# Third network, layers 1 to 3: the first weights multiplied while the blocks are turned, in front of the sums

### What does this kernel compute?

```python
# L2: h is 3125 x 128, edges src -> dst
for i in range(4):
    agg = jax.ops.segment_sum(h[src], dst, num_segments=n)
    z = agg + h
    z = jax.nn.relu(z @ W1[i] + b1[i]) @ W2[i] + b2[i]
    mean = jnp.mean(z, axis=0)
    var = jnp.var(z, axis=0)
    z = (z - mean) * jax.lax.rsqrt(var + BN_EPS) * gamma[i] + beta[i]
    h = jax.nn.relu(z)
```

### Which lines change?

In layers 1 to 3 the product with W1 is no longer made on the sums. W1 of the next layer is scaled by a power that keeps its result within 16 bits (from a bound on the layer's output, worked out during the layer by two small products and a few VectorE operations) and is then the moving matrix of the matmul that turns a block, in place of the identity. The sums then are those of h @ W1, and relu reads them from PSUM and undoes the scale. Layer 0 stays as it was. `outputs` moves from tile 11 to tile 6 of the next span. Before, gamma and beta carried the scale; now they are used as they are. W1 of a layer is loaded one layer earlier.

```diff
             def turn_block(l, b):
 ...
+                if b == 0:
+                    e.wait_ge(s_front, 2 * l + 2)
                 j, n = BLOCKS[b]
                 for m in range(n):
-                    mm = e.transpose(turned_block(b)[:, m, :], zc_of(j + m), IDF[:, :])
+                    mm = e.matmul(turned_block(b)[:, m, :], zc_of(j + m), in_front(l + 1), start=True, stop=True)
                 mm.then_inc(s_bn["tr"], 1)
```

```diff
                     for c in range(NC):
                         n = base + c + 1
                         done(E2["agg"], n)
-                        done(E2["d1"], n - 1)
-                        e.activation(first_of(STW, c), first_of(AG[c % 2], c), ACT.Copy, scale=CF)\
-                         .then_inc(E2["red"], 1)
-                        done(E2["d1"], n)
-                        done(E2["d2"], n - 1)
-                        settle()
-                        e.activation(first_of(HID, c), first_of(P1, c), ACT.Relu, bias=bias2(Q_B1, l))\
-                         .then_inc(E2["rg"], 1)
+                        if l == 0:
...
+                        else:
+                            done(E2["d2"], n - 1)
+                            e.activation(first_of(HID, c), first_of(AG[c % 2], c), ACT.Relu, bias=bias2(Q_B1, l),
+                                         scale=UNDO[:, l:l + 1]).then_inc(E2["rg"], 1)
```

```diff
-                e.wait_ge(s_wt, (l + 1) * 32)
+                e.wait_ge(s_wt, weights_landed(l))
                 for c in range(1, NC):
                     def before(t):
-                        if t == 5:
+                        if t == 5 and l == 0:
                             hidden(c - 1)
-                        if t == 11 and c < NC - 1:
+                        if t == (11 if l == 0 else 6) and c < NC - 1:
                             outputs(c - 1)
+                        if (c, t) == (3, 2) and l < LAYERS - 1:
+                            front_bound(l)
...
                 outputs(NC - 2)
-                hidden(NC - 1)
+                if l == 0:
+                    hidden(NC - 1)
                 outputs(NC - 1)
```

```diff
+            def front_weights(l, c):
+
+                if l == LAYERS - 1:
+                    return
+                w, (size, rows, inv) = in_front(l + 1), spare(l + 1)
+                if c == 1:
+                    e.wait_ge(s_wt, front_landed(l + 1))
+                    absolute(e, line, size, w)
+                    line(e.tensor_copy(rows, BOUND[:, l:l + 1].broadcast_to([P, P])))
+                    line.sync()
+                    e.sem_inc(s_front, 1)
+                if c == 3:
+                    e.wait_ge(s_bound, l + 1)
+                    line(e.tensor_scalar(inv, bound_at(l)[:, 0:P], 1 / TOP, 1e-30, ALU.mult, ALU.max))
+                    line(e.tensor_scalar(UNDO[:, l + 1:l + 2], bound_at(l)[:, P:P + 1], 1 / TOP, 1e-30, ALU.mult, ALU.max))
+                    line.sync()
+                    line(e.reciprocal(size, inv))
+                    line.sync()
+                    line(e.tensor_tensor(w, w, size, ALU.mult))
+                    line.sync()
+                    e.sem_inc(s_front, 1)
+
+            def front_bound(l):
+                (size, rows, _), to = spare(l + 1), bound_at(l)
+                e.wait_ge(s_front, 2 * l + 1)
+                e.matmul(to[:, 0:P], rows, size, start=True, stop=True)
+                e.matmul(to[:, P:P + 1], size, BOUND[:, l:l + 1], start=True, stop=True).then_inc(s_bound, 1)
```

More of the change, by code:

```diff
@@ L327, in build @@
         s_add = sem("s_add")
-        s_bline = sem("s_bline")
-        s_goh, s_gox, s_gline, s_glo, s_gpool = (sem("s_g" + n) for n in ("oh", "ox", "line", "lo", "pool"))
+        s_goh, s_gox, s_gline, s_glo = (sem("s_g" + n) for n in ("oh", "ox", "line", "lo"))
         s_lox, s_lom, s_lod, s_loc = (sem("s_lo" + n) for n in "xmdc")
@@ L344, in build @@
         s_wt = sem("s_wt")
+        s_front, s_bound = sem("s_front"), sem("s_bound")
         s_kept, s_turned = sem("s_kept"), [sem(f"s_turned{k}") for k in range(2)]
@@ L644, in program @@
             bad = e.value_load(FL[0:1, 0:1], min_val=0, max_val=1)
+            first = line if dve or pool else None
             line = Line(e, s_dve1 if dve else s_act1)
-            part_a, part_b = quick_build(role, e, line)
+            part_a, part_b = quick_build(role, e, line, first)
             with e.If(bad == 0):
@@ L657, in program @@
             with e.Else():
-                general_build(role, e)
+                general_build(role, e, first)
                 line.n = 0
@@ L721, in first_norm, with quick_build @@
             return statistics, moment, moments_told, scale, low, root, high
-        def quick_build(role, e, after):
+        def quick_build(role, e, after, line):
             statistics, moment, moments_told, scale, low, root, high = first_norm(e, XS)
@@ L731, in quick_build @@
             if role == "dve":
-                line = Line(e, s_bline)
                 regs = [e.alloc_register(f"vb{k}") for k in range(8)]
@@ L997, in quick_build, with general_build @@
             return part_a, part_b
-        def general_build(role, e):
+        def general_build(role, e, line):
             KV = GW * NT
@@ L1004, in general_build @@
                 e.wait_ge(s_rowc, KR + 13)
-                line = Line(e, s_gpool)
                 line(e.iota(iota_g, [[1, KV]], base=0, channel_multiplier=0))
@@ L1727, in layers, with in_front, weights_landed, front_landed @@
                     sum_tiles(E1, HP, c, (acc, acc), False, 1, before_of(c))
+            def in_front(l):
+                return WL1[:, 1, :] if l % 2 else WB[:, 0:P]
+            def weights_landed(l):
+                return 16 * min(3 + 2 * l, 2 * LAYERS)
+            def front_landed(l):
+                return 16 * (1 + 2 * l)
             def columns(t, p0, p1):
@@ L1818, in layer_weights @@
                     done(s_bn["w"], l)
-                    e.dma_start(WB[:, 0:P], a["L2_gnn_W1"][l]).then_inc(s_wt, 16)
+                    if l == 0:
+                        e.dma_start(WB[:, 0:P], a["L2_gnn_W1"][0]).then_inc(s_wt, 16)
                     e.dma_start(WB[:, P:2 * P], a["L2_gnn_W2"][l]).then_inc(s_wt, 16)
+                    if 0 < l < LAYERS - 1:
+                        e.dma_start(in_front(l + 1), a["L2_gnn_W1"][l + 1]).then_inc(s_wt, 16)
                 def rows_out(v, x):
@@ L1839, in layers @@
                 done(E1b["red"], NC)
+                done(E1["d2"], NC)
+                e.dma_start(in_front(1), a["L2_gnn_W1"][1]).then_inc(s_wt, 16)
                 row_piece(di_d, 0)
@@ L1860, in layers @@
                 rows_out(s1_d, DEG)
-            GAMMA, GAMMA_NEG, BETA = (NBI[:, k * LAYERS:(k + 1) * LAYERS] for k in range(3))
+            GAMMA, GAMMA_NEG, BETA = B_L2[:, Q_GA, :], NBI[:, 0:LAYERS], B_L2[:, Q_BE, :]
+            BOUND, UNDO = SDV[:, 0:LAYERS], RS[:, 0:LAYERS]
             def bias2(q, l):
@@ L1882, in layers @@
                                             in1=RS[:, 0:LAYERS], op0=ALU.mult, op1=ALU.add))
[L1883 to L1891, removed]
                 line.sync()
@@ L1959, in hop_weights, with spare, bound_at @@
                     line.sync()
+            def spare(l):
+                return (ABSW, BB[:, :], INV[:, :]) if l == 1 else tuple(STW[:, k * P:(k + 1) * P] for k in range(3))
+            def bound_at(l):
+                return P1 if l else TP
+            def front_weights(l, c):
[23 more added lines that the diff above has]
+                e.matmul(to[:, P:P + 1], size, BOUND[:, l:l + 1], start=True, stop=True).then_inc(s_bound, 1)
             def hop_bound():
@@ L2021, in layer2 @@
                             results(c)
+                            front_weights(l, c)
                             row_sums(l, c)
@@ L2024, in layer2 @@
                     line(e.tensor_tensor(BNM[:, 0:1], BNM[:, 0:1], bias2(Q_B2, l), ALU.add))
-                    if not last:
-                        line(e.tensor_copy(CF, SDV[:, l:l + 1]))
                     line.sync()
@@ L2053, in layer2 @@
                         done(E2["agg"], n)
-                        done(E2["d1"], n - 1)
-                        e.activation(first_of(STW, c), first_of(AG[c % 2], c), ACT.Copy, scale=CF)\
-                         .then_inc(E2["red"], 1)
-                        done(E2["d1"], n)
-                        done(E2["d2"], n - 1)
-                        settle()
-                        e.activation(first_of(HID, c), first_of(P1, c), ACT.Relu, bias=bias2(Q_B1, l))\
-                         .then_inc(E2["rg"], 1)
+                        if l == 0:
+                            done(E2["d1"], n - 1)
+                            e.activation(first_of(STW, c), first_of(AG[c % 2], c), ACT.Copy, scale=CF)\
+                             .then_inc(E2["red"], 1)
+                            done(E2["d1"], n)
+                            done(E2["d2"], n - 1)
```

(12 more changed lines are left out.)

### What does the profiler show before the change?

How to read it: one execution, slowest core, us unless ns; L and a number is a source line. 1 busy time by engine, 2 the same in 40 slices (tenths; PEclk the granted TensorE clock), 3 DMA queues, 4 the chain that set the end, 5 groups by cost and what they waited for, 6 DMA issues and landing times.

```text
span 1205.1 us, 19321 instructions
## 1 busy us (share of the span) xinstructions
PE 1126.8 (94%) x6308; PEld 655.3 (54%) x6308; DVE 667.1 (55%) x1974; ACT 455.0 (38%) x1351; POOL 10.9 (1%) x36
## 2 busy tenths in 40 slices
PE   3788899999999999999998998997899999999997
PEld 3566666665555554545445545445555556544644
DVE  7999899995562235464355445365554325632211
ACT  4669988986661112201211212103521214811100
POOL 1000000000000000000000000000000000000000
PEclk9997999999999999999899999999899999999999
DMA  2100000002001022434124133399921314500001
GB/s 76 25 2 1 2 2 10 2 2 50 7 11 26 25 51 62 103 65 95 32 61 88 27 85 64 71 257 194 223 69 69 89 35 107 129 25 26 16 22 31
DMA packets 208276, 70.32 MB, mean 58 GB/s; under 512 B 180949, under 2 KB 207284, under 8 KB 208174
## 3 DMA queue, kind: packets, MB, share of 16 engines
q1 hardware_dynamic: 124702, 42.31, 15.8%
q10 hardware_dynamic: 83152, 25.52, 9.5%
q0 software_dynamic: 320, 1.22, 0.3%
HBM read 20.71 MB, written 28.26 MB: 41 GB/s over the span
## 4 chain that ended last, share of the span: by engine, by line
PE 81%; DVE 8%; DMA 4%; ACT 3%; issue 3%; ACTq 1%; DVEq 0%; SPq 0%
PE PS L1224 51%; PE PS L928 8%; PE PS L2681 4%; PE PS L917 2%; PE PS L1601 2%; DMA di_d<-SM 2%; PE PS L893 2%; PE PS L2131 2%; PE PS L2137 2%; DVE HPb L792 2%; ACT ADJ L964 1%; PE PS L1719 1%; DVE HPb L789 1%; PE PS L2169 1%; DMA s_d<-SM 1%
## 5 line engine op out<-in xcount | busy, mean ns | idle before, releaser
L1224 PE MATMUL PS<-ADJ,HPb 125*128 125x500 bf16 (+2 forms) x2250 | 448.1, 355 | 0.0
L1224 PEld LDWEIGHTS PS<-ADJ,HPb 125*128 125x128 f16 x2250 | 219.5, 98 | 223.7 <-issue 32.6
L964 ACT CAST ADJ<-PS 126x72 f32 (+7 forms) x784 | 193.3, 315 | 44.3 <-PE PS L928 15.1
L1224 PE MATMUL PS<-ADJ,Zf 125*128 125x500 bf16 (+2 forms) x1050 | 202.1, 352 | 0.0
L928 PE MATMUL PS<-HPb 128*128 128x150 bf16 (+3 forms) x784 | 191.5, 349 | 4.7 <-ACT ADJ L964 3.3
L1224 PEld LDWEIGHTS PS<-ADJ,Zf 125*128 125x128 f16 x1050 | 102.4, 97 | 93.8 <-issue 1.3
L917 PEld LDWEIGHTS PS<-HPb 128*128 128x128 bf16 x642 | 84.7, 143 | 55.1 <-issue 31.3
L1905 DVE CUSTOM_DVE_ANT_0 HPb<-ADJ,HPb 125x625 bf16<-125x625 bf16 x125 | 101.4, 811 | 3.7
L2011 DVE BATCH_NORM_STATS2 WB<-PS 128x6 f32<-128x500 f32 (+2 forms) x28 | 17.6, 630 | 144.9 <-PE PS L2137 144.9
L917 PE MATMUL PS<-HPb 128*128 128x25 bf16 x642 | 87.4, 213 | 8.6 <-DVE HPb L792 6.9
L2055 ACT ACTIVATE STW<-PS,SM 128x500 f32<-128x500 f32 (+2 forms) x28 | 17.7, 632 | 198.7 <-PE PS L1224 198.7
(11 more groups left out here) (344 smaller groups left out, 1128.5 us busy)
## 6 DMA issues: line engine op xcount, KB each, us to landing
adj_d<-ADJ ACTq DMA_DIRECT2D x25, 700.0 KB
HPb<-y_d SPq DMA_DIRECT2D x19, 187.5 KB, 2.5
HPb<-di_d SPq DMA_DIRECT2D x10, 250.0 KB, 3.3
adj_d<-ADJ ACTq DMA_DIRECT2D x25, 81.2 KB
ADJ<-in_x SPq DMA_DIRECT2D x1, 1562.5 KB
q_d<-HPb SPq DMA_DIRECT2D x25, 62.5 KB
HPb<-di_d SPq DMA_DIRECT2D x5, 305.2 KB
HPb<-s_d ACTq DMA_DIRECT2D x5, 250.0 KB, 3.8
```

The source lines that it names most:

```text
L964: e.copy(to, WPS[group % BANKS][0:PD, t0 * RESTS[q]:t1 * RESTS[q]] .rearrange("p (t d) -> p t d", t=t1 - t0)).then_inc(s_mv, 1)
L1224: mm = e.matmul(accs[q], H[0:PN, t, q, 0:P], cols, start=(t == 0 and (two or q == 0)), stop=(t == NT - 1 and (two or q == 1)), skip_group_ ...
```

### What were the times without the change?

| | before |
|---|---|
| median of 3 runs | 1210.65 us (1208.72 to 1214.01) |
| span of the profiled execution | 1205.1 us |
| PE busy | 1126.8 us (94%) |
| PEld (weight loads, beside PE) busy | 655.3 us (54%) |
| DVE busy | 667.1 us (55%) |
| ACT busy | 455.0 us (38%) |
| PE's share of the chain that ended last | 81% |
| line 1224 (the sums) in that chain | 51% |
| lines 2131 and 2137 (`hidden`, `outputs`) in it | 2% each |
| line 2169 (the turn) in it | 1% |

### What was predicted before the run?

The prediction took TensorE to set the pace where the change acts: 1210.65 - 14.5 (product) - 0.5 (tail) + 8.5 (second passes) + 1.4 (bounds) = 1205.5 us, range 1200.5 to 1210.

### Faster or slower?

Run time stayed within half a per cent, down by 0.37%.

| | before | after |
|---|---|---|
| median | 1210.96 us (13 runs, 1206.35 to 1214.31) | 1205.84 us (13 runs, 1203.78 to 1208.99) |
| span of the profiled execution | 1205.1 us | 1202.1 us |
| PE busy | 1126.8 us | 1119.6 us |
| ACT busy | 455.0 us | 444.5 us |
| DVE busy | 667.1 us | 671.5 us |

The ratio of after to before is 0.9963, with a 95% interval of 0.9951 to 0.9974: 4.5 us faster, between 3.1 and 5.9 us. The medians differ by 5.1 us. Both profiled executions are among the fastest of their kernel.

A forecast was written before the change was run, and what follows sets the result against it.

The forecast's parts named there:

- The product that goes: Layers 1 to 3: dropping each span's first product, 0.84 us per 500 columns, saves 4.83 us a layer, 14.5 us in all.
- The tail: Layer tail: the seventh span's product goes, but the last product also waits for VectorE; about 0.15 us a layer, 0.5 us gained.
- The second pass: Turning of blocks: transposes become full fp32 products in two passes; 75 more passes at 0.11 to 0.13 us, taken as 8.5 us.
- The way to end slower: After each tail the lower clock holds for most of 25 turns: 16 to 20 us added, about 1214 us; slower 0.07.
- The bounds for the scale: New small products between the sums, eight passes or so, half a microsecond in each of three layers: 1.4 us added.

### Why was the prediction right, and where a step of it missed?

The prediction was 1205.5 us, the median 1205.84 us; the direction, the balance of a large gain against a large cost, and the size came out. The main cause of the outcome is this: in layers 1 to 3 the change takes the fp32 product with the first weights off TensorE, which is the engine that sets the pace there, and pays for it with a second pass in each of 75 turns. (A pass is one matmul instruction of the trace. The head of a layer runs from the relu of the block that is turned first to ScalarE's first work on the layer's first sums; the body from there to the next such relu, with the tail, the work behind the last sums, at its end.) With six such products a layer put back and nothing else, the three bodies grew by 14.54 us and the kernel took 1216.34 us, 1.0069 of the kernel before run beside it, where the change has 0.9963. With the turns set back to one pass, leaving the first weights out, the three heads shrank by 5.97 us and the kernel took 1197.42 us, a ratio of 0.9912.

**The product that goes, forecast 14.5 us.** It measured 14.54 us when put back. The step held, since TensorE never waited in the bodies ahead of their tails: in 50 us of each of the three before the change (605 to 655, 691 to 741 and 777 to 827 us) it was busy for 50.00 us, so 0.84 us of product was 0.84 us of the chain. Neither ScalarE's copy nor the earlier place of the second product had a part in it: with the product back and the copy still away the bodies were as long as before the change, but for 0.26 and 0.36 us in the two that hold the products for the bound, and with the second product moved back from tile 6 to tile 11 of the next span they moved by 0.01 us at most. The Trainium skill (FP8 and Floating Point Precision, TensorE Precision Notes) states four passes through the array for true fp32. The trace agrees: 40 sums of 500 columns in 16 bits take 8.44 us of the chain before, 0.21 us each, and the fp32 product of 500 columns takes 0.84 us, four times that, in two instructions.

**The tail, forecast 0.5 us.** This step missed in size. The bodies lost 13.92 us; two of them hold the new bounds' products of 0.36 us, so 14.64 us went, 0.1 us more than the product put back brought. What the prediction said of the reason held: the single output bank, which VectorE has to empty, ends last. It let 0.15 us come back of the 0.21 us between the end of VectorE's copy and the start of the last product; but in the same tail after the change the product, now released by that copy, still starts 0.15 us behind its end (658.78 and 658.93 us). Given a second bank, the last product was released by its relu, each tail shrank by 0.64 to 0.72 us, and the kernel took 1200.78 us, a ratio of 0.9946.

**The second pass, forecast 8.5 us.** This step was mis-sized: the heads grew by 7.2 us in the two profiled traces, by 6.2 us when the second pass alone was put into the kernel before, and shrank by 6.0 us when it alone was taken out. The spread is the clock's. The windows of 9 us from the first pass of each head, before and then after, show busy times and, third from the end, the granted clock:

```profile
575.65:584.65 9.00, 8.95 (x37) 6.15 (x38) 4.17 (x7) 5.85 (x9) 0.00 (x0) 0.65 0.00 0
663.28:672.28 9.00, 8.85 (x44) 6.10 (x45) 4.41 (x7) 5.83 (x9) 0.00 (x0) 0.81 0.00 0
749.05:758.05 9.00, 8.95 (x46) 6.32 (x47) 4.51 (x7) 5.85 (x9) 0.00 (x0) 0.81 0.01 2
```

```profile
578.38:587.38 9.00, 8.95 (x55) 7.46 (x56) 3.73 (x7) 5.95 (x9) 0.00 (x0) 0.84 0.00 0
662.41:671.41 9.00, 8.95 (x53) 7.55 (x54) 3.68 (x6) 5.60 (x9) 0.00 (x0) 0.81 0.01 2
746.24:755.24 9.00, 8.95 (x47) 7.46 (x48) 3.68 (x6) 5.25 (x8) 0.00 (x0) 0.68 0.01 2
```

At 1.2 GHz the granted clock is 0.5, so a window with clock g held it for (1 - g) x 2 x 9 us: 6.3 us at 0.65, 3.4 us at 0.81, 5.8 us at 0.68. Heads of equal clock tell the cost of the pass. At 0.81 the heads took 16.24 and 16.03 us with one pass and 18.79, 18.61, 18.56 and 18.74 us with two; at 0.65 to 0.68 they took 17.37 and 17.30 us with one, 19.73, 19.87 and 19.77 us with two. That is about 2.5 us a head at either clock, 7.5 us for three, and 1 us under the forecast. At the higher clock 25 passes of 0.11 us would be 2.75 us; where the other 0.2 us a head went stays open.

**The way to end slower.** It was that an added pass would cost 0.21 to 0.27 us because the lower clock would hold through most of the 25 turns. With two passes it held through the first ten at most: where it did, as in the third head after the change, they took 4.63 us instead of 2.66 us, 0.20 us for each added pass. In every trace the clock was back at the higher level within 6.3 us of the head's first pass, and the later turns ran at 1.09 us for ten passes.

**The bounds for the scale, forecast 1.4 us.** The estimate of eight passes or so and half a microsecond a layer was too high. They are two products of two passes each in a layer; the chain after has them in layer 2:

```profile
704.18 0.22 PE PS L1997 x2
704.41 0.12 PE PS L1998 x2
```

The span that holds them left ScalarE idle for 10.98 us where its neighbours in that layer have 10.62 us, 0.36 us more; the body of layer 0, the only one that gained nothing, grew by 0.33 us. Three times are 1.1 us.

**The sum.** By the traces the third network gave 6.4 us, 1.3 us more than the forecast 5.1 us: the tail gave 0.4 us less than forecast, but the second pass cost 1.3 us and the bounds 0.3 us less. The whole kernel gave 4.5 us (3.1 to 5.9). So it is in part luck that the median came so close: in the profiled executions the rest took 3.4 us longer after than before. Of this, 2.4 us lie ahead of the third network, and there the granted clock differed. Up to the last matmul of line 917, at 270.9 to 271.9 us, the traces of the two kernels and of five variants agree within 1.0 us. From there to ScalarE's first work on the third network's sums it took 234.0 us before, with a granted clock of 0.93 in the stretch from 350 to 375 us; 235.4 to 236.0 us in three executions with the change, at 0.86 there; and 238.0 to 238.7 us in three more, at 0.86 there and 0.93 from 300 to 325 us, where the other four had 1.00. One of the last three is the kernel before with two passes in its turns and nothing else, so this part can take as long without the change. That it is no cost of the change is likely by this, but with two traces of the code without it not shown. The 1.0 us behind the third network stays open.

### What carries over to other kernels?

Where one engine sets the pace and never waits, a piece of work that goes is worth its own duration, and one that comes costs its own: the sum can be written from the chain. In a tail where engines take turns, ask of the work that goes whether another wait ends at nearly the same moment: here a copy, a product and two handovers went and 0.1 us came back, because an output bank came free just then. To move a product to where the data has to be turned anyway is not free when the turn was a one-pass transpose: it pays only as far as the time of the product that goes is more than that of the passes added, here 4.85 us against about 2.5 us a layer.

### What did the runs show of the hardware?

The granted clock after a layer's tail was not a property of the kernel. TensorE had been idle for 2.87 us before the first pass of a head, and in the 9 us from that pass it ran at 1.2 GHz for 2.9 to 6.3 us, in the same kernel too (2.9 us in one head, 5.8 us in another of the same execution). Where the clock fell varied as well: in the kernel after 1.1 us ahead of the first pass of the third head, and 0.8 us behind that of the second. The head with 5.8 us at that clock was 1.4 us longer than the one with 2.9 us: 19.73 us against 18.35 us.

The Trainium skill (TensorE: Matmul & The Clock Gate, Part 4: PE-mode transpose) says that in one kernel transposes did not bring the clock up as other matmuls do. By that rule heads with products would leave the lower clock sooner. The six heads that turned by transposes held it for 3.4 to 6.3 us, 4.9 us on average; the fifteen that turned by products for 2.9 to 5.9 us, 3.8 us on average. The averages lean that way, but two of the six left it after 3.4 us, so the runs here do not decide it.
